# Attention a: steps between units moved in the plan, and products on TensorE that nobody reads

**Trace summary.** One profiled execution on the slowest core, in us unless ns is written; L12 is line 12 of the kernel. 1 busy time (PEld: TensorE's weight loads), 2 busy tenths in 40 slices (PEclk: granted clock), 3 DMA queues, 4 the chain that ended last, 5 costly groups with the idle time before them and its releaser, 6 DMA issues.

```text
span 1242.0 us, 22551 instructions
## 1 busy us (share of the span) xinstructions
PE 1019.3 (82%) x7580; PEld 669.5 (54%) x7637; DVE 639.6 (52%) x1452; ACT 429.0 (35%) x918; POOL 356.8 (29%) x397
## 2 busy tenths in 40 slices
PE   5568877888898988776799999946758999999990
PEld 3345554555555454643466666625546656666660
DVE  4466554556455353695753333358784543333335
ACT  3434345444352431231233333322323323333330
POOL 5456443213020100127612222212120451222220
PEclk9678869679677585597899999977877999999995
DMA  6366321101000000735611121131001231121116
GB/s 226 72 190 202 114 77 39 44 22 31 6 6 22 1 1 1 243 101 182 217 49 56 56 59 60 47 115 35 17 19 58 86 102 44 60 59 55 55 42 211
DMA packets 66265, 95.67 MB, mean 77 GB/s; under 512 B 8536, under 2 KB 50648, under 8 KB 66072
## 3 DMA queue, kind: packets, MB, share of 16 engines
q1 hardware_dynamic: 44120, 62.20, 16.2%
q0 software_dynamic: 6816, 18.65, 4.2%
q10 hardware_dynamic: 15264, 13.94, 4.2%
HBM read 47.24 MB, written 36.77 MB: 68 GB/s over the span
## 4 chain that ended last, share of the span: by engine, by line
PE 28%; issue 13%; DVE 8%; POOL 4%; DMA 3%; ACT 2%; SPq 1%; DVEq 0%; POOLq 0%
PE bank L2232 24%; POOL slots_y L1757 3%; PE bank L2328 2%; DMA stage<-in_we 1%; PE bank L2289 1%; DMA gat<-slots_y 1%; DVE work L1632 1%; DVE x L2128 1%; DVE wl L2051 1%; POOL slots_x L1744 1%; PE bank L2242 1%; DVE xnb L1967 1%; POOL place_i L1751 1%; DVE wh L2045 1%; DVE st L1945 1%
## 5 line engine op out<-in xcount | busy, mean ns | idle before, releaser
L2074 DVE TENSOR_TENSOR work<-bank,work 128x512 f32<-128x512 f32 x110 | 75.8, 689 | 257.1 <-ACT work L1833 256.9
L2232 PE MATMUL bank<-wl,xh 128*128 (+1 forms) x438 | 169.5, 387 | 3.9 <-issue 1.2
L1757 POOL DMA_INDIRECT slots_y<-work,place_i x78 | 76.7, 983 | 269.9 <-ACT work L1846 265.1
L2232 PE MATMUL bank<-wh,xh 128*128 (+1 forms) x386 | 149.4, 387 | 0.1
L2232 PE MATMUL bank<-wh,xl 128*128 (+1 forms) x440 | 133.4, 385 | 0.0
L2232 PE MATMUL bank<-wh,hTh 128*128 (+1 forms) x440 | 120.9, 275 | 9.3 <-DVE hTl L2078 9.3
L2232 PE MATMUL bank<-wh,hTl 128*128 (+1 forms) x440 | 120.9, 275 | 0.0
L2232 PE MATMUL bank<-wl,hTh 128*128 (+1 forms) x440 | 120.8, 275 | 0.0
L1846 ACT ACTIVATE work<-bank 128x256 f32<-128x256 f32 x78 | 30.0, 385 | 222.5 <-PE bank L2232 211.2
L1833 ACT ACTIVATE work<-bank 128x512 f32<-128x512 f32 x110 | 65.3, 593 | 78.8 <-PE bank L2232 75.0
L1744 POOL DMA_INDIRECT slots_x<-xnb,slot_i x64 | 66.9, 1046 | 78.6 <-DVE slot_i L2038 60.4
(11 more groups left out here) (251 smaller groups left out, 2033.4 us busy)
## 6 DMA issues: line engine op xcount, KB each, us to landing
stage<-in_we SPq DMA_DIRECT2D x27, 512.0 KB, 4.9
slots_x<-arena SPq DMA_DIRECT2D x13, 771.0 KB, 5.1
xs<-slots_x ACTq DMA_DIRECT2D x78, 128.5 KB, 2.1
gat<-slots_y SPq DMA_DIRECT2D x32, 256.0 KB, 3.0
arena<-wraw SPq DMA_DIRECT2D x32, 128.0 KB, 2.1
rows_s<-xnb SPq DMA_DIRECT2D x32, 128.0 KB, 2.6
xs<-rows_s ACTq DMA_DIRECT2D x28, 128.0 KB, 2.3
qs<-arena SPq DMA_DIRECT2D x48, 64.0 KB, 2.0
```

What stands on the lines that cost most here:

```text
L1757: pool.indirect_dma_start(slots_y, bass.IndirectOffsetOnAxis(ap=place_i[:, j:j + 1], axis=0), ysb[:, j % 2, :], None).then_inc(y_out[j % 2 ...
L2074: dve.tensor_tensor(hh[:, par, :], bank[U[par]][:, :], sg[:, par, :], ALU.mult).then_inc(h_ready, 1)
L2232: return pe.matmul(out, lhs, rhs, start=start, stop=stop, skip_group_check=True)
```

**Starting point.**

| what | before |
|---|---|
| time, median of 3 runs | 1240.33 us (1237.96 to 1267.38) |
| time of the profiled execution | 1243.78 us |
| its span, first to last instruction | 1242.0 us |
| mean granted clock of TensorE over the span | 0.841 |
| PE busy over the span | 1019.3 us, 82% |
| DVE, ACT, POOL busy over the span | 639.6, 429.0, 356.8 us |
| attention a | the first 16 of 40 slices, to about 497 us |

**Reference program.**

```python
q, k = rope(q), rope(k)                                   # 32 heads of 8
sc = einsum('bhnqd,bhnkd->bhnqk', qb, kb) * scale         # inside blocks of 64
out_local = einsum('bhnqk,bhnkd->bhnqd', masked_softmax(sc, causal), vb)
pa = softmax(einsum('hmd,bhnsd->bhnms', pq, kb) * scale)  # landmarks
lmf = einsum('bhnms,bhnsd->bhnmd', pa, vb)                # 32 rows a batch
lmf = lmf + attention(lmf) @ w_lm_out + b_lm_out
ra = softmax(einsum('bhnmd,bhnsd->bhnms', l2q, kb) * scale)
lmf = lmf + einsum('bhnms,bhnsd->bhnmd', ra, vb) @ w_l2t_out + b_l2t_out
gk, gv = split(lmf @ w_lm_kv + b_lm_kv)
out_global = einsum('bhqk,bhkd->bhqd', masked_softmax(q @ gk.T * scale, g_mask), gv)
gate = sigmoid(x @ w_gate + b_gate)
out = ((1 - gate) * out_local + gate * out_global) @ w_out + b_out
```

**Patch.**

`plan` puts the same steps into other slots. The preparation of batches 1 to 3 begins at slots 1, 13 and 27 in place of 0, 12 and 24, the key steps stand three slots later, landmark steps and the two weight loads move by some slots, and the first eight steps of the attention to landmarks are spread over four slots and the other 28 over fourteen. The last step of attention a stands in slot 143 (before 141); the table keeps its 160 slots.

TensorE also makes products whose results nobody reads. Each goes to a score bank and is overwritten by the next start of a group there. One of 128 x 512 in bf16 stands ahead of each of the 64 score blocks. In units 2 and 3 of each tile, and in the four units ahead of the first, `busy` makes one before and one after the first slot of steps: 68. Behind the last unit there is one in each of 24 slots. `busy` first waits for the maximum of the last-but-one score block of the next tile. 13 more, of 128 x 128 in float32, stand in the preparation of batch 0. So 156 of the 169 have 512 columns.

```diff
@@ -156,30 +156,29 @@
 def plan():
 
     slots = [[] for _ in range(2 * (16 * B + 4) + 24)]
-    for b in range(1, B):
-        first = 12 * (b - 1)
-        for i in range(15):
-            slots[first + i].append(("prepare", b, i))
-        for i, at in enumerate((8, 9, 11, 13, 15)):
+    for b, first in zip(range(1, B), (1, 13, 27)):
+        for i, at in enumerate((0, 1, 1, 3, 4, 5, 7, 7, 8, 9, 10, 11, 11, 12, 19)):
+            slots[first + at].append(("prepare", b, i))
+        for i, at in enumerate((7, 9, 11, 12, 13)):
             slots[first + at].append(("attend", b, i))
-        for i, at in enumerate((-16, -15, -12)):
+        for i, at in enumerate((-13, -12, -9)):
             slots[32 * b + at].append(("keys", b, i))
     first = 41
-    for i, at in enumerate((0, 3, 4, 5, 7, 9, 10, 11, 12, 13, 14, 15, 18, 30)):
+    for i, at in enumerate((0, 3, 4, 5, 7, 9, 10, 10, 11, 12, 14, 14, 16, 29)):
         slots[first + at].append(("landmarks", 0, i))
-    slots[first - 2].append(("weights", 0, 0))
-    slots[first + 11].append(("weights", 0, 1))
-    tokens = first + 16
-    for b in range(B):
-        for i, at in enumerate((0, 1, 3, 5, 7, 8, 10, 11)):
-            slots[tokens + 14 * b + at].append(("attend", B + b, i))
+    slots[first - 7].append(("weights", 0, 0))
+    slots[first + 6].append(("weights", 0, 1))
+    for b, first in enumerate((56, 70, 85, 97)):
+        for i, at in enumerate((0, 1, 3, 5, 6, 7, 9, 10)):
+            slots[first + at].append(("attend", B + b, i))
         if b < B - 1:
-            slots[max(tokens + 14 * b + 9, 32 * b + 43)].append(("back", b, 0))
-    for b, at in enumerate((70, 88, 106, 125)):
+            slots[max(first + 8, 32 * b + 43)].append(("back", b, 0))
+    for b, first in enumerate((69, 86, 107, 126)):
         for i in range(GLOBAL_STEPS):
-            slots[at + 17 * i // GLOBAL_STEPS].append(("global", b, i))
+            at = 4 * i // 8 if i < 8 else 4 + 14 * (i - 8) // 28
+            slots[first + at].append(("global", b, i))
     for i in range(FILLS):
-        slots[1 + 2 * i].append(("fill", 0, i))
+        slots[2 + 2 * i].append(("fill", 0, i))
     return slots
 
 
@@ -187,6 +186,7 @@
 GLOBAL_STEPS = 36
 PLAN = plan()
 CASTS = 9
+WARM = {"scores": 1, "early": 1, "late": 1, "tail": 1, "first": 1}
 GROWS = ROWS + NB
 
 
@@ -1302,6 +1302,8 @@
                 if u >= 4 and g == 1:
                     pe.wait_ge(nm_row, tt)
                 out = bank[SB[u % 2]]
+                for _ in range(WARM["scores"]):
+                    mm(out[:, :], identb[:, :], causal[:, :].unsqueeze(1).broadcast_to([P, 8, S]))
                 mm(out[:, :], identb[:, :], causal[:, :].unsqueeze(1).broadcast_to([P, 8, S]), True, False)
                 for c in (2 * g, 2 * g + 1):
                     for blk in range(2):
@@ -1309,6 +1311,13 @@
                                  qs[0:PARTS, b, c, t * P + S * blk:t * P + S * blk + S],
                                  kd[0:PARTS, tt % KD, c, blk, :, :].rearrange("p i s -> p (i s)"), False, c % 2 == 1)
                 ins.then_inc(s_ps, 1)
+
+            def busy(tt, n):
+
+                if n:
+                    pe.wait_ge(smax, min(4 * tt + 7, 4 * NT - 1))
+                for _ in range(n):
+                    mm(bank[SB[0]][:, :], identb[:, :], causal[:, :].unsqueeze(1).broadcast_to([P, 8, S]))
 
             def maxima_rows(tt):
                 pe.wait_ge(nmh_ready, tt + 1)
@@ -1504,17 +1513,23 @@
                     attend(0, 0)
                 if s == 11:
                     attend(0, 2)
+                for _ in range(WARM["first"]):
+                    mm(bank[SB[0]][:, 0:P], ident, ident)
             attend(0, 3)
             pe.wait_ge(c_cast, CASTS)
             for u in range(-4, UNITS):
                 tt, g = u // 4, u % 4
                 if u >= 0:
                     scores_t(u)
+                if g >= 2:
+                    busy(tt, WARM["early"])
                 if g < 2 and tt + 1 < NT:
                     scores(4 * tt + 4 + 2 * g)
                 jobs(2 * u + 8)
                 if u >= 1:
                     weighted(u - 1)
+                if g >= 2:
+                    busy(tt, WARM["late"])
                 if g < 2 and tt + 1 < NT:
                     scores(4 * tt + 5 + 2 * g)
                 if g == 3 and tt + 1 < NT:
@@ -1522,6 +1537,7 @@
                 jobs(2 * u + 9)
             weighted(UNITS - 1)
             for n in range(2 * UNITS + 8, len(PLAN)):
+                busy(NT, WARM["tail"])
                 jobs(n)
```

**Estimate beforehand.** TensorE, often at half clock, was taken to bound attention a: 1240 - 85 + 42 + 2 = about 1199 us, raised to 1208 as not all low time would go; range 1168 to 1250 us.

**Effect.** Change in run time: -2.8%.

The changed kernel took 1206.59 us (median of 4 runs, 1202.36 to 1208.70) against 1242.69 us before (4 runs, 1237.96 to 1267.38). The ratio is 0.9718, with a 95% interval of 0.9669 to 0.9766: faster, by 36 us. The profiled execution took 1202.36 us, its span is 1200.6 us at a mean granted clock of 0.897 (before 1242.0 us at 0.841).

The account below looks back on a forecast made before the run.

Parts of the forecast that it names:

- 85 - 9 - 42 - 2 = 32 us net: Whole kernel: 85 us given back, less 42 for products and 2 for slots; not all low time going raises 1199 to 1208.
- TensorE sets the pace in attention a, at half the pace at half the clock: Attention a: TensorE bounds it; at half clock half the work gets done, 96 against 48 products by the values.
- A full clock gives back 85 us: Attention a, 31 to 497 us: 240 us at the lower level would give back up to 120 us; 85 taken.
- 156 products cost 42 us: TensorE's path: 156 added products of 512 columns cost at most 60 us, 33 at 2.4 GHz; 42 taken.
- The moved steps are worth 5 us either way: The steps put into other slots were to change the time by 5 us, faster or slower.
- If the products hold the clock up, the change wins; if not, 1280 us: Attention a: long, dense added products lift the clock, about 1199 us; otherwise they lengthen TensorE's path to about 1280 us.
- the other side: Clock stays; 156 products at about 0.3 us each lengthen TensorE's path to about 1280 us; slower by over 2%: 0.16.
- Two more slots at the end cost 2 us: Behind the last unit of attention a: two more slots were to cost about 2 us.

**Why the prediction held as a number and failed as a reason.**

**The main cause of the measured outcome is the new order of the steps, not the added products.** With the new order alone and no added product the kernel took 0.960 of the time before (0.951 to 0.968), and 0.967 (0.960 to 0.974) in a second set of runs; with order and products together 0.972 (0.967 to 0.977) and 0.964 (0.954 to 0.974). The time forecast, 1208 us, was met at 1206.6 us, because two errors cancelled: the added products were to win 85 - 9 - 42 - 2 = 32 us net and won about nothing on the new order, and the order was to be worth 5 us and is worth 43 to 50.

- *TensorE sets the pace in attention a, at half the pace at half the clock.* In part. With the change the time at the lower clock ("low time", 2 x (1 - mean clock) x length) fell from 224 to 80 us there, and the stretch from 447.7 to 399.9 us. But over 89 executions of nine kernels 1 us at the lower clock cost 0.36 us of time (a line fitted within each kernel's runs on one chip), not 0.5. And before the change TensorE was idle for 72.9 of the 447.7 us, to which the prediction gave no price.
- *A full clock gives back 85 us.* As a rate this was well sized: 85 of 240 us is 0.35, and 0.36 was measured. But it was credited to the products. On the new order they took away 79 to 91 us of low time, an estimate of 28 to 33 us at 0.36; the order alone took 53 to 70 us off the whole span without any of them.
- *156 products cost 42 us.* At equal low time they cost about 30 us on the new order and 20 on the old one, perhaps as that had more idle time for them: an estimate from the spans and low times of the runs with and without them. Length times mean clock rises by 41 to 42 us on the new order and by 35 on the old, but it grows with the clock too, so it prices them too high. At 2.4 GHz 156 x 512 columns are 33 us. The Trainium skill ("TensorE: Matmul & The Clock Gate", section "Wait — 56ns, not 53.3ns?") states 215.7 ns from one such product to the next at the full clock, an estimate of 33.6 us for 156. The 30 us of the new order are near that, the 20 us of the old one below it. The recorded 387 to 412 ns of one product is no price for it.
- *The moved steps are worth 5 us either way.* **This is the step that failed.** They are worth 50 us on one chip and 43 on another (1253.3 to 1203.5 us, 1241.4 to 1198.4 us). In attention a they took away 22 to 25 us of idle time of TensorE (72.9 us before, 47.4 and 50.9 in two traces of the order alone), 14 us of it in the preparation of batches 1 to 3, and over the span 53 to 70 us of low time. The late moves alone (landmark steps, weight loads, attention to landmarks) gave 0.981 of the time before (0.968 to 0.993), the early moves alone (preparation of batches 1 to 3 with their keys) 1.002 (0.998 to 1.007).
- *If the products hold the clock up, the change wins; if not, 1280 us.* They do hold it up (0.893 against 0.860 to 0.867 without them), but cut from 512 to 64 columns in the same places they left the clock at 0.863. But on the new order what they give back is about what they cost. On the old order, with more low time to win, they gained 1.3% (0.987, 0.980 to 0.995). With 288 of them on the new order the kernel took 1215.4 us against 1203.5 us with none. Whether the 156 gain or lose a few us on the new order is not settled. (The sum of the other side, 1240 + 156 x 0.3, is 1287 us and not 1280.)
- *Two more slots at the end cost 2 us.* About right: from the maxima of the last tile to the end of attention a it is 48.5 us before and 50.0 and 51.0 us in two traces of the order alone. In the changed kernel VectorE is done at 448.3 us, and the last of the unread products ends at 449.6 us, just ahead of the next stage at 449.9, so there the products hold it up by another 1.3 us.

Where did the reasoning go astray? The waits of TensorE before the change were short, the longest 5.1 us between 66 and 147 us and 7.0 us in all of attention a, and looked too small to matter beside 224 us of low time. Yet TensorE's idle time adds up to those 72.9 us, and one of them was shown to cost more than its length. With the early moves alone TensorE stood 7.3 us for a weight load with its clock at 0.50 in the 5 us in which it came back to work, and the sixteen products behind it took 3.79 us in place of 2.05. With that load issued five slots sooner and nothing else moved, the ratio to before went from 1.002 to 0.984 (0.979 to 0.989): some 22 us, give or take 8, from a wait of 7.3, of which 10 us are seen around the wait itself. The Trainium skill ("TensorE: Matmul & The Clock Gate", section "HAM oscillation — how this bites in real kernels") says that a wait for a DMA can throttle the array so that the work behind it starts cold. This trace agrees, by the 0.50. What keeps the clock up in the later stretch that the order shortens most, 65.4 to 42.0 us at a clock of 0.92 in place of 0.71, stays open: the waits there are 3.0 us at most before and 1.9 us after.

**What to carry to other kernels.**

Before adding work that only keeps TensorE's clock up, try what moving the existing steps wins: here it took idle time and low time away at no cost in work, and after that the added products no longer paid visibly. When a change has two parts, switch each off by itself before crediting either; here the profile of the whole change spoke for the wrong one. And split a length into length x clock and the low time: the first is steadier than the time (within 14 us over six executions of one kernel whose times spread over 23), and the second shows what became of the clock. But don't price low time at half of itself; fit the price from repeated executions of one kernel.

**What the runs showed of the hardware.**

- 156 products of 64 columns in the same places left the mean clock at 0.863 (0.860 to 0.867 without any), 156 of 512 made it 0.893 to 0.905, and 288 of 512 made it 0.904 on another chip. So their presence alone did not lift it.
- A recorded busy TensorE at half clock can be nearly full: before the change, 330 to 360 us is busy for 30.00 us at a clock of 0.54.
- Executions of one kernel differ mostly through the clock. The new order alone ran from 1189.32 us at clock 0.879 to 1212.24 us at 0.851 on one chip, and length x clock stayed between 1030 and 1044 us, the higher one at the higher clock. Over all kernels 1 us more at the lower clock went with 0.36 us more of time.
